# Two-layer graph network: x loaded in 32x32 squares, lr transposed two tiles at once, the diagonal and some transformed conv weights on GpSimd

## The chip, the cores and the metric

The kernel runs on one core of a Trainium2 chip. The metric is the device time of one execution in microseconds; before the change the median of three runs is 416.21 us (416.19 to 416.26). PE is the matrix engine, DVE the vector engine, ACT the scalar engine, POOL is GpSimd, SP is the engine that issues most DMAs.

## The reference, cut to what matters

The inputs are `x` (32 graphs, 256 nodes, 128 features) and a 0/1 adjacency `adj` (32 x 256 x 256). Two layers follow each other, each with a residual and a LayerNorm over the features.

```python
# layer 0, per graph
h      = relu(bn1(conv1(xc)))                    # 1x1 conv over nodes, xc is x transposed
x_conv = relu(bn2(conv2(h)) + xc)                # 17 taps along the nodes
s      = x @ w_se.T + b_se                       # 3 numbers per node
A      = exp(-squared_distance(s, s)) * adj
x_nmp  = A @ relu(x @ w_msg.T + b_msg)
gi, gh = concat(x_conv, x_nmp) @ w_ih.T + b_ih, x @ w_hh.T + b_hh
r, z   = sigmoid(gi_r + gh_r), sigmoid(gi_z + gh_z)
y      = x + (1 - z) * tanh(gi_n + r * gh_n) + z * x
x1     = layernorm(y)
# layer 1
h      = (1 + eps) * x1 + adj @ x1
out    = layernorm(x1 + relu(h @ W1 + b1) @ W2 + b2)
```

## The kernel before, in words

The 32 graphs are worked on in 16 pairs (512 nodes, four tiles of 128), held with the features on the partitions. One program per engine is written out by hand; engines meet through semaphores only, so the order of calls in each engine's block is the order of work. A prologue builds the weights, a loop of 15 iterations (`i` = 0 to 14) runs the pairs as a pipeline, and a tail finishes pairs 14 and 15. "Even" and "odd" below are the parity of `i`. In iteration `i` the kernel takes pair `i` through the gates, finishes layer 1 of pair `i-1`, stores pair `i-2`, computes the messages of pair `i+2` and transposes x and runs the first conv of pair `i+3` (`head(i)`, none from `i` = 13 on).

*x.* `load_x` (SP, L411) loads a pair with one DMA, nodes on the partitions. `turn_x` (PE, L1363) transposes its four tiles into PSUM, `copy_x` (ACT, L590) copies PSUM twice, rounded to `x_hi` and as it is to `xT`, and `split_x` (DVE, L855) writes the remainder `x_lo`, reading PSUM and `x_hi`. Products at fp32 accuracy are three matmuls (hi by hi, lo by hi, hi by lo).

*The first conv* of pair `i+3` (`first_conv`, PE, L1390) needs `x_lo`, and a bank that is free when ACT has copied a point product (`copy_minus`, L645), in even iterations that of point -1/2; `first_conv_out` (ACT, L596) then writes its hidden rows, which the neighbour products of even iterations wait for.

*The second conv* works on pairs of pairs. Its 17 taps are transformed to weights at the points 1, -1, 2, -2, 1/2, -1/2 and infinity; each point is a product (`point_minus`, `point_plus`, L1295 to L1326) with the hidden rows combined likewise (`v_...`, DVE). DVE joins the products (`conv_pair`, L918, `conv_sum`, L930). In the prologue the weights come in waves of transposes into PSUM, ACT's rounded copy (`copy_wave`, L729) and DVE's remainder (`split_wave`, L861). Weights at +-1 (`u_unit`) and +-1/2 (`u_half`, L1098 to L1105) are formed by DVE ahead of their transposes; weights at +-2 by PE alone, eight matmuls with scaled identities in each of two waves (`mix_wave`, L1354). The batch norm's scale (L1077 to L1084) is in the prologue too: DVE, one power on GpSimd (L486), three small steps on DVE.

*Messages and distances.* `messages` (PE) leaves x times the message and s weights in PSUM; `message_out` (DVE, L957) adds the biases in two steps (`s_nat`, then `msg_pre`). `build_lr` (GpSimd, L491) writes, for each tile, 24 columns for the left and 24 for the right factor of the distance product, 128 columns a tile; `turn_lr` (PE, L1421) transposes the four tiles, `copy_rows` (ACT, L622) copies left and right, `distances` (PE, L1438) multiplies, ACT takes the exponential, `mask` (DVE, L982) multiplies by the adjacency.

*Adjacency.* adj is loaded in 32x32 squares by four DMAs a pair; `turn_adj` (DVE, L972) transposes the squares in one instruction. After the mask, `adj_diagonal` (DVE, L989) adds 1 + eps to the diagonal, for layer 1's product (`aggregate`, PE, L1503).

*DVE's list.* At the end of an iteration: `new_gate` (L1002, waits for ACT's reset gate), `message_out`, a split, `ln2_residual` (L1049, L1054, waits for PE's output product `gin_out`). At the start of the next: `state_out` (L1010; waits for GpSimd's `d`, L554), the statistics of both LayerNorms, `turn_adj`, `split_x`, `conv_pair`, `mask`, `adj_diagonal`. PE meanwhile: `gin_out`, `turn_lr`, a point product, `turn_y` (waits for `state_out`), `distances`, `turn_x`, a point product, the x gates, `first_conv`, in even iterations one more point product, then the neighbour products (L1483, `neighbours`, wait for the mask). GpSimd: `scale_shift` (L519, one power of LayerNorm), `build_lr`, `add_b2`, `d`.

Of the kernel before, what the change touches and what calls it, by code (L numbers as in the profile page):

```python
# [13 lines left out]
def build_program(nc, x, adj, w_se, b_se, conv1_w, bn1_g, bn1_b, bn1_m, bn1_v, conv2_w, bn2_g, bn2_b, bn2_m,  # L14
# [30 lines left out]
    SQ = 32  # L45
    assert D == P and M == P and HID == 2 * P and TAPS == 17 and PAIRS % 2 == 0 and PAIRS >= 6
# [37 lines left out]
    x_pairs = x.rearrange("(i b) (m p) d -> i m b p d", b=BP, p=2)  # L84

# [4 lines left out]
    with ExitStack() as ctx:  # L90
# [41 lines left out]
        bmsg_row = sb("bmsg_row", [P, D])  # L132
        bse_row = sb("bse_row", [P, 3])
# [6 lines left out]
        x_nat = [sb(f"x_nat{k}", [P, BP, 2, D]) for k in range(NAT_RING)]  # L140
# [15 lines left out]
        msg_pre = sb("msg_pre", [P, TILES, D])  # L156
        msg = [sb(f"msg{k}", [P, TILES, D]) for k in range(2)]
        s_nat = sb("s_nat", [P, TILES, 3])
        s_sq = sb("s_sq", [P, TILES, 3])
        lr = sb("lr", [P, TILES, P], F32R)  # L160
# [32 lines left out]
        x1 = sb("x1", [P, TILES, D])  # L193

# [38 lines left out]
        u_ready = sem("u_ready")  # L233
        w_turned = sem("w_turned")
# [52 lines left out]

        x_ready = sem("x_ready")
        s_ready = sem("s_ready")
# [3 lines left out]
        adj_diag_ready = sem("adj_diag_ready")  # L293
# [33 lines left out]
        x1b_ready = sem("x1b_ready")  # L327
        tail_rstd = sem("tail_rstd")
# [63 lines left out]

        def turn_bank(k):
            return {1: GNH, 2: GR}.get(k, A1)
# [15 lines left out]
        def _(sp):  # L410
            def load_x(k):  # L411
                if k >= NAT_RING:
                    sp.wait_ge(x_turned, k - NAT_RING + 1)
                sp.dma_start(x_nat[k % NAT_RING][:], x_pairs[k]).then_inc(x_loaded[k % NAT_RING], 16)
# [46 lines left out]
        def _(pool):  # L461
# [14 lines left out]
            for dst, vector in ((bse_row, b_se), (bmsg_row, b_msg), (b2_row, b2), (eps_col, eps)):  # L476
                pool.dma_start(dst[:], vector.partition_broadcast(P)).then_inc(rows_loaded, 16)

            pool.memset(lr[:].bitcast(F32), 0.0).then_inc(consts_ready, 1)
            pool.wait_ge(consts_ready, 2)  # L480
            pool.memset(lr[:, :, 18:24].bitcast(F32), 1.0).then_inc(consts_ready, 1)
            pool.memset(lr[:, :, S_PAD + 12:S_PAD + 18].bitcast(F32), 1.0).then_inc(consts_ready, 1)
            pool.wait_ge(consts_ready, 4)
# [7 lines left out]
            def build_lr(k):  # L491
# [4 lines left out]
                pool.wait_ge(s_ready, k + 1)  # L496
                pool.tensor_tensor(s_sq[:], s_nat[:], s_nat[:], ALU.mult)
# [84 lines left out]
        def _(act):  # L582
# [170 lines left out]
            copy_x(2)  # L753
            v_first(0, 1)
            copy_minus(0, 0)
            copy_rows(0)
            shift_x(0)
            shift_x(1)
            copy_wave(4)
# [955 lines left out]
```

## Time and profile before

| | us |
|---|---|
| median of three runs | 416.21 (416.19 to 416.26) |
| the profiled execution: time, and its span | 416.19, 414.40 |
| PE busy | 392.8 (95% of the span) |
| DVE busy | 347.0 (84%) |
| ACT busy | 251.8 (61%) |
| POOL busy | 132.0 (32%) |
| chain of work that ended last | PE 63%, DVE 21%, ACT 5%, POOL 4% of the span |

The span is what the profile covers; the rest of an execution's time lies around it. Busy time counts an instruction from its start to its modelled end; PE's instructions overlap, so a group's mean duration is more than the distance from one to the next. "Idle before" is the time in which the engine had nothing running before an instruction, with the engine that ended it. The granted clock of PE is at its full level all through.

### The profile page before, as it was taken

The page shows a single profiled execution, that of the slowest core. Times are in us where ns is not written, and L with a number is a line of the kernel's source. Part 1 is how long each engine was busy: PE and PEld are TensorE (multiplying, and loading weights), DVE is VectorE, ACT ScalarE, POOL GpSimd, SP SyncE. Part 2 cuts the span into 40 slices and gives each one's busy share as a digit, 9 for nine tenths or more (in the row PEclk, how much of TensorE's full clock was granted, in tenths as well). Part 3 has the DMA queues.
Part 4 walks back from the last instruction along what each step waited for, and adds up shares of the span by engine and source line. Part 5 has one row for each costly group of instructions (what it writes and reads, how often), then busy time and mean ns, then how long its engine had stood idle before and what let it go on. Part 6 is the DMA issues. An engine that isn't in the chain of part 4 may idle for free.

```text
span 414.4 us, 7015 instructions
## 1 busy us (share of the span) xinstructions
PE 392.8 (95%) x2382; PEld 343.9 (83%) x2382; DVE 347.0 (84%) x761; ACT 251.8 (61%) x479; POOL 132.0 (32%) x306
## 2 busy tenths in 40 slices
PE   6999978999999999999999999999999999999784
PEld 6899767888888898888888898888889888888553
DVE  6799978698969989698969989698969988695886
ACT  2566366567675667557675768556765766547253
POOL 5132021251415123241414214241514315270224
PEclk9999999999999999999999999999999999999998
DMA  8802002030301203030301203020110202000001
GB/s 231 215 26 69 9 20 59 2 77 27 76 27 49 55 2 97 5 78 25 78 27 36 67 2 77 27 51 28 33 44 1 70 8 52 25 4 25 2 25 51
DMA packets 44361, 19.47 MB, mean 47 GB/s; under 512 B 34547, under 2 KB 44166, under 8 KB 44198
## 3 DMA queue, kind: packets, MB, share of 16 engines
q1 hardware_dynamic: 44030, 17.77, 16.2%
q10 hardware_dynamic: 168, 1.12, 0.8%
q0 software_dynamic: 128, 0.13, 0.3%
q8 instruction: 19, 0.31, 0.3%
q14 instruction: 16, 0.13, 0.1%
HBM read 14.82 MB, written 4.19 MB: 46 GB/s over the span
## 4 chain that ended last, share of the span: by engine, by line
PE 63%; DVE 21%; ACT 5%; issue 4%; POOL 4%; DMA 1%; POOLq 0%; DVEq 0%; ACTq 0%
PE ps L1483 13%; PE ps L1278 11%; PE ps L1280 11%; PE ps L1279 11%; PE ps L1537 4%; POOL d L554 3%; DVE adjT L979 2%; PE ps L1526 2%; PE ps L1417 2%; PE ps L1524 2%; PE ps L1525 2%; DVE st L1022 1%; DMA late<-in_L_gnn_conv_w_dram 1%; DVE st L1028 1%; DVE yT L1015 1%
## 5 line engine op out<-in xcount | busy, mean ns | idle before, releaser
L1278 PE MATMUL ps<-v_hi,w_hi 128*128 128x256 f32 x272 | 81.7, 301 | 1.9 <-DVE v_lo L911 1.7
L1279 PE MATMUL ps<-v_lo,w_hi 128*128 128x256 f32 x272 | 77.5, 285 | 0.0
L1280 PE MATMUL ps<-v_hi,w_lo 128*128 128x256 f32 x272 | 77.4, 284 | 0.0
L554 POOL TENSOR_TENSOR d<-xT,n_t 128x512 f32<-128x512 f32 x15 | 22.8, 1523 | 107.5 <-ACT n_t L675 107.5
L1278 PEld LDWEIGHTS ps<-v_hi,w_hi 128*128 128x128 f32 x272 | 51.3, 189 | 3.8 <-DVE v_lo L911 1.9
L1279 PEld LDWEIGHTS ps<-v_lo,w_hi 128*128 128x128 f32 x272 | 51.4, 189 | 0.8
L1280 PEld LDWEIGHTS ps<-v_hi,w_lo 128*128 128x128 f32 x272 | 51.4, 189 | 0.0
L530 POOL TENSOR_TENSOR late<-x,b_row 128x512 f32<-128x512 f32 x14 | 18.2, 1302 | 74.4 <-DVE v_t L877 51.6
L1483 PE MATMUL ps<-amask,msg 128*128 128x256 f32 x128 | 30.8, 384 | 3.3 <-issue 2.4
L939 DVE SCALAR_TENSOR_TENSOR yc<-m_pm,ls,yc 128x512 f32<-128x512 f32 x48 | 33.8, 747 | 0.0
L1537 PE MATMUL ps<-gin,hidden 128*128 128x128 f32 x256 | 31.5, 276 | 0.6 <-ACT hidden L716 0.4
L1483 PE MATMUL ps<-adjT,x 128*128 128x256 f32 x128 | 30.4, 380 | 0.9 <-DVE x L1210 0.9
L1537 PEld LDWEIGHTS ps<-gin,hidden 128*128 128x128 f32 x256 | 30.0, 192 | 1.3 <-ACT hidden L849 0.6
L1005 DVE SCALAR_TENSOR_TENSOR u<-r_t,ghn 128x512 f32<-128x512 f32 x15 | 10.4, 692 | 24.7 <-ACT r_t L669 24.7
L1483 PEld LDWEIGHTS ps<-amask,msg 128*128 128x128 f32 x128 | 23.1, 190 | 9.0 <-issue 6.5
L632 ACT ACTIVATE ps<-ps 128x1024 f32<-128x1024 f32 x16 | 16.1, 1008 | 21.9 <-PE ps L1447 21.9
L643 ACT ACTIVATE v_hi<-v_t 128x552 fp32r<-128x552 f32 (+1 forms) x32 | 19.6, 612 | 15.7 <-DVE v_t L877 15.0
L1483 PEld LDWEIGHTS ps<-adjT,x 128*128 128x128 f32 x128 | 24.1, 190 | 4.7 <-DVE x L1210 1.0
L911 DVE TENSOR_TENSOR v_lo<-v_t,v_hi 128x552 fp32r<-128x552 f32 (+1 forms) x32 | 21.2, 662 | 5.6 <-ACT v_hi L643 5.4
L724 ACT ACTIVATE late<-late,shift,rstd 128x128 f32<-128x128 f32 x60 | 24.6, 488 | 1.1 <-POOL shift L525 1.1
L523 POOL TENSOR_TENSOR rstd<-var,minus_half 128x8 f32<-128x8 f32 (+1 forms) x16 | 24.5, 1530 | 0.0
L669 ACT ACTIVATE r_t<-ps,b_rs 128x512 f32<-128x512 f32 x15 | 10.3, 690 | 23.2 <-PE ps L1280 23.2
(202 smaller groups left out, 1067.9 us busy)
## 6 DMA issues: line engine op xcount, KB each, us to landing
adj_sq<-in_adj_dram SPq DMA_DIRECT2D x64, 128.0 KB, 2.8
x_nat<-in_x_dram SPq DMA_DIRECT2D x16, 256.0 KB, 2.7
out_dram<-late SPq DMA_DIRECT2D x15, 256.0 KB, 2.2
late<-in_L_gnn_conv_w_dram ACTq DMA_DIRECT2D x1, 1088.0 KB, 5.6
ih_nat<-in_L_gnn_w_ih_dram SPq DMA_DIRECT2D x1, 384.0 KB, 4.0
gin<-in_L_gnn_W_dram SPq DMA_DIRECT2D x2, 128.0 KB, 3.3
out_dram<-late SPq DMA_DIRECT2D x2, 128.0 KB, 1.7
hh_nat<-in_L_gnn_w_hh_dram SPq DMA_DIRECT2D x1, 192.0 KB, 8.0
```

Of the source, the lines that this page charges most:

```text
L523: pool.tensor_tensor(rstd[:, slots], var[:, slots], minus_half[:, slots], ALU.pow).then_inc(ln_rstd, 1)
L530: pool.tensor_tensor(x1b, x1[:], b2_row[:].unsqueeze(1).to_broadcast([P, TILES, D]), ALU.add)\
L554: pool.tensor_tensor(d[:], xT[i % T_RING][:], n_t[:], ALU.subtract).then_inc(d_ready, 1)
L643: act.activation(v_hi[:, vs, :], v_t[:, vs, :], ACT.Copy).then_inc(v_hi_ready, 1)
L724: ins = act.activation(out_tile(i)[:, t, :], y2[:, t, :], ACT.Identity, bias=shift[:, TILES + t:TILES + t + 1], scale=rstd[:, TILES + t:TI ...
L911: dve.tensor_tensor(v_lo[:, vs, :], v_t[:, vs, :], v_hi[:, vs, :].bitcast(F32), ALU.subtract)\
L939: ins = dve.scalar_tensor_tensor(sums(q, p1), pm, ls[:, p1, a:a + 1], sums(q, p1), ALU.mult, ALU.add)
L1278: pe.matmul(dst, w_hi[:, block_, :], moving_hi, start=start, stop=False)
L1279: pe.matmul(dst, w_hi[:, block_, :], moving_lo, start=False, stop=False)
L1280: return pe.matmul(dst, w_lo[:, block_, :], moving_hi, start=False, stop=stop)
L1483: ins = pe.matmul(ps[:, bank, k * N:(k + 1) * N].rearrange("c (p n) -> c p n", p=2), stationary[:, 2 * k + t, :], columns, start=(t == 0), ...
L1537: ins = pe.matmul(ps[:, bank, t * P:(t + 1) * P], hidden[:, h, t * P:(t + 1) * P], gin2[:, h, :], start=(h == 0), stop=(h == 1))
```

## The change

Five edits. (1) From pair 4 on (`NATURAL` = 4) x is loaded in 32x32 squares by four DMAs and transposed by one DVE instruction from SBUF to SBUF, at the end of the iteration before the one that uses it; ACT then copies once, ahead of the exponential, and DVE's remainder reads two SBUF tiles. (2) `lr` is 64 columns a tile, so that one PE transpose takes two tiles, and ACT copies four pieces. (3) `message_out` is one DVE step over messages and s together. (4) The diagonal is added by GpSimd, after y of the pair; the adjacency of even pairs and of the last pair is transposed at the end of the iteration before. (5) In the prologue the weights at +-1/2, and those at +-2 of the later two of four groups, are formed by GpSimd and transposed by PE; one `mix_wave` and DVE's four sums for +-1/2 go, and waves 4 and 5 move.

```diff
-        x_nat = [sb(f"x_nat{k}", [P, BP, 2, D]) for k in range(NAT_RING)]
+        x_in = [sb(f"x_in{k}", [P, T]) for k in range(NAT_RING)]
...
-        lr = sb("lr", [P, TILES, P], F32R)
+        lr = sb("lr", [P, TILES, 2 * S_PAD], F32R)
...
+        u_double, parts_double = ([tile[:, k * N:(k + 1) * N].rearrange("o (i g) -> o i g", g=2) for k in range(2)]
+                                  for tile in (z_t, r_t))
...
@@ sync: load_x @@
+                else:
+                    for at in range(P // SQ):
+                        dst = tile[at * SQ:(at + 1) * SQ].rearrange("n (p r c) -> n p r c", p=2, c=SQ)
+                        sp.dma_start(dst, x_squares[k, at]).then_inc(loaded, 16)
...
@@ gpsimd: prologue @@
+            def scaled_parts(parts, taps, square, step):
+                for k in range(2):
+                    ins = pool.tensor_scalar(parts[k], taps[:, :, :, 2 + k], square, 0.0, ALU.mult, ALU.add)
+                ins.then_inc(step, 1)
+            def whole_parts(parts, taps, step):
+                pool.wait_ge(step, 1)
+                for k in range(2):
+                    ins = pool.tensor_tensor(parts[k], parts[k], taps[:, :, :, k], ALU.add)
+                ins.then_inc(step, 1)
+            def both_signs(weights, parts, alpha, step, ready):
+                pool.wait_ge(step, 2)
+                pool.tensor_scalar(weights[1], parts[1], alpha, 0.0, ALU.mult, ALU.add).then_inc(step, 1)
+                pool.wait_ge(step, 3)
+                pool.tensor_tensor(weights[0], parts[0], weights[1], ALU.subtract).then_inc(step, 1)
+                pool.wait_ge(step, 4)
+                pool.tensor_tensor(weights[1], parts[0], weights[1], ALU.add).then_inc(ready, 1)
+            pool.wait_ge(conv2_loaded, 16)
+            pool.wait_ge(u_ready, 1)
+            scaled_parts(parts_double, late_taps, 4.0, double_step)
             pool.wait_ge(bn_var, 1)
             pool.tensor_tensor(bn_r[:], bn_t[:], minus_half[:, 0:2], ALU.pow).then_inc(bn_rsqrt, 1)
+            whole_parts(parts_double, late_taps, double_step)
+            both_signs(u_double, parts_double, 2.0, double_step, double_ready)
             pool.wait_ge(bn_ready, 1)
...
             build_lr(0)
+            pool.wait_ge(u_ready, 2)
+            scaled_parts(parts_half, all_taps, 0.25, half_step)
+            whole_parts(parts_half, all_taps, half_step)
+            both_signs(u_half, parts_half, 0.5, half_step, half_ready)
...
@@ gpsimd: loop, behind d @@
+                pool.wait_ge(y_ready, i + 1)
+                if i == 0:
+                    pool.wait_ge(eps_ready, 1)
+                adj_diagonal(i)
...
@@ scalar: copy_x, copy_rows @@
+                if k >= NATURAL:
+                    act.wait_ge(x_squared, k - NATURAL + 1)
+                    act.activation(x_hi[k % RING][:], xT[k % T_RING][:], ACT.Copy).then_inc(x_hi_ready, 1)
+                    return
...
-                act.activation(left[:], ps[0:S_ROWS, GNH, :], ACT.Copy)
-                act.activation(right[:], ps[S_PAD:S_PAD + S_ROWS, GNH, :], ACT.Copy).then_inc(rows_ready, 1)
+                for n, tile in enumerate((left, right)):
+                    for t in range(2):
+                        at = (2 * t + n) * S_PAD
...
@@ vector @@
+            def turn_x(k):
+                dve.wait_ge(x_loaded[k % NAT_RING], 16 * x_transfers(k))
+                squares = x_in[k % NAT_RING][:].rearrange("n (p b r) -> n b p r", p=2, b=BP)
+                dve.transpose(xT[k % T_RING][:].rearrange("c (b p r) -> c b p r", b=BP, p=2), squares).then_inc(x_squared, 1)
...
-                dve.tensor_tensor(s_nat[:].rearrange("c (k t) f -> c k t f", k=2), msg_tiles[:, :, :, P:P + 3],
-                                  bse_row[:].unsqueeze(1).unsqueeze(1).to_broadcast([P, 2, 2, 3]), ALU.add)\
-                    .then_inc(s_ready, 1)
...
-            dve.scalar_tensor_tensor(parts_half[0], taps[:, :, :, 2], 0.25, taps[:, :, :, 0], ALU.mult, ALU.add)
-            dve.scalar_tensor_tensor(parts_half[1], taps[:, :, :, 3], 0.25, taps[:, :, :, 1],
-                                     ALU.mult, ALU.add).then_inc(tap_terms, 1)
+            split_wave(4)
             conv_pair(0, 0)
-            dve.wait_ge(tap_terms, 2)
-            for k, alpha in enumerate((-0.5, 0.5)):
-                ins = dve.scalar_tensor_tensor(u_half[k], parts_half[1], alpha, parts_half[0], ALU.mult, ALU.add)
-            ins.then_inc(u_ready, 1)
-            split_wave(4)
...
-                turn_adj(i)
+                if i == 0 or not even:
+                    turn_adj(i)
                 if head(i) is not None:
                     split_x(head(i))
...
                 mask(i)
-                adj_diagonal(i)
...
+                if not even or i == PAIRS - 2:
+                    turn_adj(i + 1)
                 new_gate(i)
...
+                if i + 1 < PAIRS and head(i + 1) is not None:
+                    turn_x(head(i + 1))
                 if i >= 1:
                     ln2_residual(i)
...
             conv_second(last)
-            turn_adj(last)
             state_out(last - 1)
...
@@ tensor @@
-                for t in range(TILES):
-                    ins = pe.transpose(ps[:, GNH, t * P:(t + 1) * P], lr[:, t, :].bitcast(F32), ident[:])
+                for k in range(BP):
+                    two_tiles = lr[:].bitcast(F32).rearrange("c (k t) f -> c k (t f)", k=BP)[:, k, :]
+                    ins = pe.transpose(ps[:, GNH, k * P:(k + 1) * P], two_tiles, ident[:])
...
             pe.wait_ge(msgse_ready, 1)
-            mix_wave(4, (2, 3))
+            pe.wait_ge(double_ready, 1)
+            turn_wave(4)
...
                 if i == 0:
+                    pe.wait_ge(half_ready, 1)
+                    pe.wait_ge(w_split, 5)
+                    turn_wave(5)
                     pe.wait_ge(h1_ready, 3)
                     turn_wave(6)
                 distances(i)
-                if head(i) is not None:
+                if head(i) is not None and head(i) < NATURAL:
                     turn_x(head(i))
```

## Rows read from the trace of the kernel before

**Rows 1.** PE's timeline: iterations 4, 5, 13, 14 (start us, us, engine, line, idle before in brackets)

```profile
128.05 0.66 PE L1500 MATMUL ps<-ident,yT 128*128 128x128 f32 x4
133.43 0.47 PE L1399 MATMUL ps<-x_hi,conv_hi 128*128 128x512 f32 x1 [0.23 <-ACT m_minus L649]
133.96 0.40 PE L1401 MATMUL ps<-x_hi,conv_lo 128*128 128x512 f32 x1
136.03 1.89 PE L1483 MATMUL ps<-amask,msg 128*128 128x256 f32 x8
158.28 1.97 PE L1483 MATMUL ps<-amask,msg 128*128 128x256 f32 x8 [0.17 <-issue]
345.84 1.97 PE L1483 MATMUL ps<-amask,msg 128*128 128x256 f32 x8 [0.69 <-issue]
369.14 1.89 PE L1483 MATMUL ps<-amask,msg 128*128 128x256 f32 x8
```

**Rows 2.** the chain of waits, at the start of iteration 14 (start us, us, what)

```profile
361.96 0.70 DVE yT L1015
362.71 0.66 PE ps L1500 x4
```

**Rows 3.** DVE's timeline: iterations 4, 5 and 13

```profile
125.72 0.69 DVE L1054 TENSOR_TENSOR late<-ps,late 128x512 f32<-128x512 f32 x1 [0.38 <-PE ps L1537]
150.11 0.69 DVE L1054 TENSOR_TENSOR late<-ps,late 128x512 f32<-128x512 f32 x1 [0.56 <-PE ps L1537]
156.97 1.21 DVE L987 TENSOR_TENSOR amask<-ps,adjT 128x1024 f32<-128x1024 f32 x1
338.33 0.69 DVE L1054 TENSOR_TENSOR late<-ps,late 128x512 f32<-128x512 f32 x1 [0.56 <-PE ps L1537]
```

**Rows 4.** ACT's and POOL's timeline, iteration 4

```profile
129.41 1.01 ACT L632 ACTIVATE ps<-ps 128x1024 f32<-128x1024 f32 x1 [2.07 <-PE ps L1447]
130.49 1.65 POOL L523 TENSOR_TENSOR rstd<-var,minus_half 128x8 f32<-128x8 f32 x1
134.55 1.06 ACT L605 ACTIVATE hs<-ps,bn_shift,bn_scale 128x256 f32<-128x256 f32 x2
```

**Rows 5.** DVE's and PE's timeline, last iteration and tail

```profile
380.35 0.69 DVE L1005 SCALAR_TENSOR_TENSOR u<-r_t,ghn 128x512 f32<-128x512 f32 x1 [2.93 <-ACT r_t L669]
384.42 1.23 DVE L979 STREAM_TRANSPOSE adjT<-adj_sq 128x1024 f32<-128x1024 f32 x1
387.10 0.63 PE L1500 MATMUL ps<-ident,yT 128*128 128x128 f32 x4 [1.38 <-DVE yT L1015]
```

**Rows 6.** POOL's and DVE's timeline where both run: the end, and the start

```profile
404.27 1.41 POOL L564 TENSOR_TENSOR late<-x,b_row 128x256 f32<-128x256 f32 x2 [1.44 <-DVE late L1054]
405.14 0.57 DVE L1034 TENSOR_TENSOR half<-st 128x4 f32<-128x4 f32 x1
11.53 0.16 DVE L1084 TENSOR_TENSOR bn_shift<-cols,bn_t 128x2 f32<-128x2 f32 x1
```

**Rows 7.** POOL's timeline: what its operations take

```profile
22.29 0.36 POOL L515 TENSOR_SCALAR lr<-lr 128x12 fp32r<-128x12 f32 x2
22.60 0.39 POOL L536 CAST gin_hi<-gin 128x256 fp32r<-128x256 f32 x1
149.07 1.28 POOL L554 TENSOR_TENSOR d<-xT,n_t 128x512 f32<-128x512 f32 x1 [8.67 <-ACT n_t L675]
```

**Rows 8.** PE's and DVE's timeline in the start, 23 to 36 us

```profile
23.20 0.71 PE L1359 MATMUL ps<-yT,late 128*128 128x256 f32 x2
26.67 0.58 PE L1399 MATMUL ps<-x_hi,conv_hi 128*128 128x512 f32 x1
28.61 0.75 DVE L895 SCALAR_TENSOR_TENSOR ev<-g 128x552 f32<-128x552 f32 x1
32.12 0.73 DVE L911 TENSOR_TENSOR v_lo<-v_t,v_hi 128x552 fp32r<-128x552 f32 x1
35.23 0.39 PE L1278 MATMUL ps<-v_hi,w_hi 128*128 128x256 f32 x1
```

More of the change, by code:

```diff
@@ L233, in build_program @@
         u_ready = sem("u_ready")
+        double_step = sem("double_step")
+        double_ready = sem("double_ready")
+        half_step = sem("half_step")
+        half_ready = sem("half_ready")
         w_turned = sem("w_turned")
@@ L390, in build_program, with wait_xT, x_transfers @@
         STEPS = 6
+        def wait_xT(engine, k):
+            if k < NATURAL:
+                engine.wait_ge(xT_ready, k + 1)
+            else:
+                engine.wait_ge(x_squared, k - NATURAL + 1)
+        def x_transfers(k):
+            return sum(1 if j < NATURAL else P // SQ for j in range(k % NAT_RING, k + 1, NAT_RING))
         def turn_bank(k):
@@ L411, in load_x @@
             def load_x(k):
-                if k >= NAT_RING:
-                    sp.wait_ge(x_turned, k - NAT_RING + 1)
-                sp.dma_start(x_nat[k % NAT_RING][:], x_pairs[k]).then_inc(x_loaded[k % NAT_RING], 16)
+                before = k - NAT_RING
+                if before >= NATURAL:
+                    sp.wait_ge(x_squared, before - NATURAL + 1)
+                elif before >= 0:
+                    sp.wait_ge(x_turned, before + 1)
+                tile, loaded = x_in[k % NAT_RING], x_loaded[k % NAT_RING]
+                if k < NATURAL:
+                    sp.dma_start(tile[:].rearrange("m (b p d) -> m b p d", b=BP, p=2), x_pairs[k]).then_inc(loaded, 16)
+                else:
+                    for at in range(P // SQ):
+                        dst = tile[at * SQ:(at + 1) * SQ].rearrange("n (p r c) -> n p r c", p=2, c=SQ)
+                        sp.dma_start(dst, x_squares[k, at]).then_inc(loaded, 16)
             def load_adj(i):
@@ L619, in relu_msg @@
                     act.wait_ge(xn_done, k - 1)
-                act.activation(msg[k % 2][:], msg_pre[:], ACT.Relu).then_inc(msg_ready, 1)
+                act.activation(msg[k % 2][:], msg_pre[:, :, 0:P], ACT.Relu).then_inc(msg_ready, 1)
             def copy_rows(i):
@@ L774, in _ @@
                 if i == 0:
+                    copy_wave(5)
                     copy_wave(6)
+                elif head(i) is not None:
+                    copy_x(head(i))
                 exponential(i)
@@ L1219, in _ @@
             mask(last)
-            adj_diagonal(last)
             dve.wait_ge(agg_done, last - 1)
@@ L1371, in turn_x @@
                     pe.wait_ge(x_ready, k)
[L1372 to L1373 removed]
                 for t in range(TILES):
[L1375 removed]
+                    ins = pe.transpose(ps[:, turn_bank(k), t * P:(t + 1) * P], x_in[k % NAT_RING][:, t * P:(t + 1) * P],
                                        ident[:])
@@ L1511, in aggregate @@
                 if bank == A1:
-                    if head(i + 1) is not None:
-                        pe.wait_ge(x_ready, head(i + 1) + 1)
-                    elif i >= 1:
+                    if i == 0:
+                        pe.wait_ge(x_ready, NATURAL)
+                    else:
                         pe.wait_ge(y2_ready, i)
@@ L1604, in _ @@
                 distances(i)
-                if head(i) is not None:
+                if head(i) is not None and head(i) < NATURAL:
                     turn_x(head(i))
```

92 lines of the change are left out of this document (51 added, 41 removed).

## The prediction, made before the changed kernel ran

> **What bounds the kernel.** I read the busy table, PE's timeline over whole iterations, the chain of waits, and DVE's timeline where PE waits. The table makes it look simple: PE is busy 95% of the span, so every transpose taken off PE would come off the time. PE's timeline says no. An even iteration (4) runs from its turn of y at 128.05 to the neighbour products at 136.03, 7.98 us; iteration 14, also even but with no x left to turn and no first conv, takes 6.43 (362.71 to 369.14) [rows 1, 2]. The first conv itself is 0.53 to its third product and some 0.25 for that one, 0.78 [rows 1]. So 7.98 - 6.43 - 0.78 = 0.77 us of iteration 4 is the x turn plus PE's wait for m_minus ahead of the first conv, which the row names [rows 1].
>
> An odd iteration is another matter. Iteration 13 has neither x turn nor first conv, and yet PE stands 0.69 us ahead of the neighbour products [rows 1]; iteration 5 has both and still stands 0.17. What they wait for is DVE's list: the second residual (L1054), which needs PE's output product, then state, statistics, adjacency transpose, x split, pair sums, mask. In iteration 5 it runs from 150.11 to the mask's end at 158.18, and the products start at 158.28 [rows 1, 3]; in iteration 13 they start 7.51 us behind L1054 (338.33, 345.84), in iteration 5 8.17, the difference being the x split. The reader should see that in an odd iteration DVE sets the next product, and PE's transposes are covered.
>
> **The change, part by part.** The sum is made against the profiled execution's 416.19 us (span 414.40, 1.79 around it); the median of the runs is 416.21.
>
> *Odd iterations: 0.* None of the DVE steps above goes: the adjacency transpose stays ahead of the x split there, and the diagonal that leaves DVE stood behind the mask. PE's saved turns of x and lr become a longer wait for amask.
>
> *Even iterations 2 to 12, six of them: -0.70 each, -4.2.* The adjacency transpose of an even pair moves to the end of the iteration before, where DVE waits for the reset gate (in iteration 14 it stands 2.93 us there, against 1.23 for the transpose [rows 5]). So m_minus comes over a microsecond earlier, PE's wait goes, and with the x turn the 0.77 could go whole. What is late next: the neighbour products also wait for the hidden rows of the first conv (L605, done 134.55 + 1.06 = 135.61, 0.42 ahead of need [rows 1, 4]). These stand on ACT behind LayerNorm 1, which waits for GpSimd's power (130.49, 1.65 us [rows 4]). The x split now reads two SBUF tiles and can hold that power back by about half a microsecond; I get 135.33 in place of 136.03. Bounds: 0.5 and 0.77 each, -3.0 to -4.6.
>
> *lr two tiles at once: 0.* It stands just ahead of the turn of y, which the chain enters from DVE's yT (361.96 + 0.70, then 362.71 [rows 2]); PE arrives earlier and waits longer. ACT copies the rows in four pieces rather than two, but copies x once rather than twice, and before the exponential it stands 2.07 us [rows 4].
>
> *DVE's turn of x.* Half an adjacency transpose, 1.23 / 2 = 0.62 [rows 5]; it goes ahead of L1054, where DVE stands 0.38 in one parity and 0.56 in the other [rows 3], and the joined message sum gives back about 0.1. Nearly covered: 0 to +0.15 in six iterations; I take 0, since the state update behind it waits for GpSimd's d too.
>
> *Diagonal on GpSimd: 0 in the loop.* 1.28 us, the price of d [rows 7], from y's end; GpSimd's next step needs DVE's statistics, some two microseconds later. The x loads become four issues each on SP, but are asked for three pairs ahead.
>
> *Tail: -1.2.* The last adjacency transpose (384.42, 1.23) stands between PE's output product and yT, and PE stands 1.38 us for that yT [rows 5]. It moves in front of the 2.93 us wait. Bounds: -1.0 to -1.6.
>
> *Start: +2.7.* Three steps. (a) The double weights run on GpSimd around the power for the batch norm. A small DVE operation with two SBUF inputs takes 0.16 alone, 0.57 when GpSimd is inside an addition: it waits for its end [rows 6]. Three such operations (to L1084, done at 11.69) now meet additions of 0.70 (two in 1.41 [rows 6]): two nearly whole, the third in part, +1.3; 0 if each slips between, 2.0 if none does. Hidden rows, point products and messages all stand behind it. (b) lr's first build ends at 22.65 [rows 7]; it now waits for the whole message sum (0.69 in place of 0.16) and meets more two-input DVE work: 22.65 + 1.3 + 0.9 = 24.9. (c) Only then come the half weights: four additions of 1.28 and three one-input operations on 128x512. The trace has no one-input operation of that size: a cast of half the columns takes 0.39 [rows 7], so 0.39 to 0.78 each; I take 0.65, twice the columns being nearer twice the time. With hand-overs 5.1 + 1.95 + 0.3 = 7.35. In that stretch DVE has six operations with two SBUF inputs (from L895, 28.61, to L911, 32.85, without the message sum 3.5 us [rows 8]), taken in turns with GpSimd's: 24.9 + 7.35 + 3.5 = 35.7. One more turn, copy and two splits, 2.2, and the point products that began at 35.23 [rows 8] begin at 37.9: +2.7. PE's eight matmuls saved (23.20 to 26.67, 3.47 us, against four transposes of some 0.45) and DVE's four sums end up inside this wait. Lower bound: no meeting, and the half weights there when PE comes, 3.0 won less 1.8 because their first wave is turned later, -1.2. Upper: 2.0 in (a), 0.78 in (c), +3.8.
>
> Of the one-input operations the Trainium skill (GPSIMD Engine Reference, section 4.1 Engine selection) says that they run roughly at line rate, while it advises against elementwise work there. An estimate from its 1.2 GHz is 0.43 each; by it the sum would be 412.8.
>
> **Sum:** 416.19 - 4.2 - 1.2 + 2.7 = 413.5 us.
>
> **Rivals.**
> *The start costs nothing (0.21).* Half weights ready when PE wants them, start -1.2: 409.6. For it: GpSimd is idle between its two builds. Against: the two-input row of 0.57.
> *PE's time counts in full (0.06).* 80 transposes (twelve pairs of x, two for each lr) at about 0.115 (0.77 less the wait of some 0.3, over four) and 3.0 in the start, 12.2 off: 404.0. For it the 95%; against it iteration 13.
> *The half weights are much slower (0.13).* Place: GpSimd's seven operations. The taps are read 17 words apart, which no GpSimd row shows. At 1.8 times 7.35 us the list ends 5.9 later: 419.4. It decides from about 2.7 us more, where the start eats the loop's and the tail's gain.
> *DVE's turn of x shares GpSimd's port (0.07).* Place: behind the new gate. It would wait for d (149.07 + 1.28 = 150.35), and L1054, due at 150.11, would start at 150.97; in the other parity about 1.3 late, as d itself comes behind DVE's split. Twelve such delays of about 1.1: 413.5 + 13 = 426.5. The trace has no transpose beside a long GpSimd operation, so it can't be excluded; it decides if the two ever exclude each other. The Trainium skill (SBUF — State Buffer, section Who interferes with whom) says that a DVE instruction with one SBUF input outside the two-port modes does not contend; no row here shows that for a transpose.
>
> **How the numbers follow.** My case has 0.53, 0.05 of which lies within 0.2% (0.8 us, about what a measurement can tell; the three runs lie within 0.07). Faster: 0.48 + 0.21 + 0.06 = 0.75. Same: 0.05 + 0.02 of the slow half weights = 0.07. Slower: 0.11 + 0.07 = 0.18. The range reaches from the free start, 409.6 with 0.4 for the loop's bound, to the start's upper bound with the loop's lower one, 416.19 - 3.0 - 1.0 + 3.8 = 416.0, and 1.0 on for half weights a little slower: 409.2 to 417.0.
>
> **What would show it.** Right: in even iterations no idle ahead of the first conv and 7.2 to 7.4 us from turn of y to neighbour products; in odd ones a wait for amask grown to 0.6 to 0.8 with L1054 to products still 8.2; the turn of y in the tail without the 1.38; PE idle by several us near 32 to 37. Wrong: odd iterations shorter than 8.0 on that stretch, bn_shift done before 12.2, the half weights done before 33, or a DVE transpose well over 0.7 beside GpSimd's d.

## The result, and the profile after

The changed kernel takes 418.72 us (median of 4 runs, 418.33 to 419.42); the kernel before 416.21. Ratio 1.0063, 95% interval 1.0048 to 1.0078: slower by 2.5 us, where 413.5 (409.2 to 417.0) was forecast. The profiled execution took 418.9 with a span of 417.1. Its page, busy time and granted clock in 40 slices:

```profile
PE 387.0 (93%) x2290; PEld 337.9 (81%) x2290; DVE 345.0 (83%) x737; ACT 252.6 (61%) x499; POOL 179.5 (43%) x337
...
PEclk9997898999999999999999999999999999999999
```

PE has less to do than before and is busy for a smaller share; slices 4, 5 and 7, from 31 to 73 us, stand below full speed.

Read the trace by the turn of y, once in each iteration. It splits the difference into three parts, from the two PE timelines:

| stretch | before | after | difference | forecast |
|---|---|---|---|---|
| span's start to turn of y, iteration 1 | 58.29 | 66.23 | +7.94 | +2.7 |
| from there to turn of y, iteration 13 | 282.12 | 278.49 | -3.63 | -4.2 |
| from there to the span's end | 73.99 | 72.38 | -1.61 | -1.2 |

The ends of the first row are PE's turns of y of iteration 1, before and after:

```profile
58.29 0.60 PE L1500 MATMUL ps<-ident,yT 128*128 128x128 f32 x4
66.23 0.60 PE L1585 MATMUL ps<-ident,yT 128*128 128x128 f32 x4
```

The loop and the tail did nearly what was said; the start lost almost three times its term. First the loop and the tail, on the engines' timelines of the changed kernel (start us, us, engine, line; idle before in brackets):

```profile
135.40 0.66 PE L1585 MATMUL ps<-ident,yT 128*128 128x128 f32 x4 [0.26 <-DVE yT L1104]
139.99 0.40 PE L1483 MATMUL ps<-x_hi,conv_hi 128*128 128x512 f32 x1
142.81 0.45 PE L1568 MATMUL ps<-amask,msg 128*128 128x256 f32 x1
...
155.91 1.28 POOL L626 TENSOR_TENSOR d<-xT,n_t 128x512 f32<-128x512 f32 x1 [9.06 <-ACT n_t L762]
156.26 0.70 DVE L946 STREAM_TRANSPOSE xT<-x_in 128x512 f32<-128x512 f32 x1
156.96 0.69 DVE L1143 TENSOR_TENSOR late<-ps,late 128x512 f32<-128x512 f32 x1
165.02 1.32 PE L1568 MATMUL ps<-amask,msg 128*128 128x256 f32 x5 [0.56 <-issue]
...
390.01 0.63 PE L1585 MATMUL ps<-ident,yT 128*128 128x128 f32 x4 [0.26 <-DVE yT L1104]
```

These answer to [rows 1, 3, 5]. Even iteration 4: no idle ahead of the first conv, and 7.41 us from turn of y to neighbour products in place of 7.98. Odd iteration 5: PE stands 0.56 us for the mask where it stood 0.17. Tail: PE stands 0.26 for yT, not 1.38.

Now the start. GpSimd's and DVE's timelines, against bn_shift done at 11.69 [rows 6]:

```profile
9.30 1.79 POOL L524 TENSOR_SCALAR r_t<-late 128x256 f32<-128x256 f32 x2 [3.53 <-DVE hidden L1162]
11.17 0.72 POOL L546 TENSOR_TENSOR bn_r<-bn_t,minus_half 128x2 f32<-128x2 f32 x1
11.92 0.82 DVE L1169 TENSOR_TENSOR bn_scale<-cols,bn_r 128x2 f32<-128x2 f32 x1 [1.35 <-POOL bn_r L546]
12.77 0.77 DVE L1171 TENSOR_TENSOR bn_t<-cols,bn_scale 128x2 f32<-128x2 f32 x1
13.58 0.16 DVE L1173 TENSOR_TENSOR bn_shift<-cols,bn_t 128x2 f32<-128x2 f32 x1
...
24.67 0.95 POOL L577 TENSOR_SCALAR lr<-lr 128x12 fp32r<-128x12 f32 x2
27.91 3.08 POOL L530 TENSOR_TENSOR adjT<-adjT,late 128x512 f32<-128x512 f32 x2
29.62 1.95 DVE L993 SCALAR_TENSOR_TENSOR ev<-g 128x552 f32<-128x552 f32 x1
31.61 0.74 DVE L973 SCALAR_TENSOR_TENSOR v_t<-ev 128x276 f32<-128x276 f32 x1
32.27 1.52 DVE L975 SCALAR_TENSOR_TENSOR v_t<-ev 128x276 f32<-128x276 f32 x1
33.56 1.35 POOL L539 TENSOR_TENSOR amask<-adjT,amask 128x512 f32<-128x512 f32 x1
33.71 2.56 DVE L1037 SCALAR_TENSOR_TENSOR yc<-m_pm,ls,yc 128x512 f32<-128x512 f32 x2
38.69 1.28 DVE L962 TENSOR_TENSOR w_lo<-ps,w_hi 128x512 fp32r<-128x512 f32 x2
```

The power stands behind two one-input operations, and then two small DVE operations (128x2) of 0.16 take 0.82 and 0.77 beside GpSimd's additions: bn_shift is done 2.05 later. lr is built at 25.6, the half weights at 34.9, and DVE's own work beside them is stretched: the three sums of hidden rows and the two conv sums (L993 to L1037) take 6.8 us, where the kernel before needs 3.1 for the same (from 28.61 on [rows 8]). The split that the point products wait for stands at 38.69, behind all that. PE's timeline shows what it does meanwhile:

```profile
34.97 1.24 PE L1438 MATMUL ps<-ident,amask 128*128 128x128 f32 x8 [1.93 <-POOL amask L539]
37.03 0.84 PE L1532 MATMUL ps<-right,left 24*128 24x256 f32 x4 [0.82 <-DVE msg_pre L1064]
39.52 0.88 PE L1438 MATMUL ps<-ident,hh_nat 128*128 128x128 f32 x3 [0.61 <-DVE w_lo L962]
40.05 0.56 PE L1363 MATMUL ps<-v_hi,w_hi 128*128 128x256 f32 x1
41.05 0.41 PE L1364 MATMUL ps<-v_lo,w_hi 128*128 128x256 f32 x1
41.26 0.41 PE L1365 MATMUL ps<-v_hi,w_lo 128*128 128x256 f32 x1
```

The point products begin at 40.05 (35.23 before, 37.9 forecast), and then each starts 0.21 after the last, not 0.12. The windows say why (length in us; busy us of PE, PEld, DVE, ACT, POOL with their instructions; the granted clock; DMA share and GB/s):

```profile
20.00:30.00 10.00, 8.21 (x64) 7.67 (x64) 7.22 (x13) 6.33 (x15) 7.56 (x16) 1.00 0.25 40
30.00:40.00 10.00, 6.64 (x44) 5.66 (x43) 9.90 (x16) 4.49 (x9) 8.90 (x18) 0.87 0.00 2
40.00:50.00 10.00, 10.00 (x55) 9.33 (x54) 7.74 (x13) 4.68 (x11) 0.00 (x0) 0.79 0.41 81
60.00:70.00 10.00, 8.09 (x44) 7.18 (x44) 6.62 (x18) 5.37 (x11) 4.10 (x5) 0.83 0.17 26
```

From 30 to 40 PE was busy 6.64 of 10 us (10.00 before), and TensorE fell to the lower of its two levels, 1.2 GHz: 0.87 is 2.6 us of that window at half speed, its end (single microseconds read 1.00 up to 37 and 0.50 from 38 on), and 0.79 is 4.2 us of the next one, 40.05 to 44.25, where products take 0.21. The 15 products and two gates here take 1.81 more than before. The same happens once more from 61.5 to 64.7, behind a wait of 1.90 for v_lo, for another 1.5. So +7.94 reads as: point products 4.82 late, lower level 3.3, and 0.2 won elsewhere. The prediction had a number for the first and none for the second.

### The profile page after: what moved, and what is told of

Its sections match the earlier page's. It is cut to its first block, busy times and chain, and to the rows that moved or that the text cites. A ratio compares the mean times of both kernels' runs of the same rounds, so it can differ in the third digit from the quotient of the medians.

```text
span 417.1 us, 6912 instructions
## 1 busy us (share of the span) xinstructions
PE 387.0 (93%) x2290; PEld 337.9 (81%) x2290; DVE 345.0 (83%) x737; ACT 252.6 (61%) x499; POOL 179.5 (43%) x337
## 4 chain that ended last, share of the span: by engine, by line
PE 64%; DVE 21%; issue 7%; ACT 3%; POOL 2%; DMA 1%; DVEq 0%; POOLq 0%
PE ps L1568 14%; PE ps L1363 12%; PE ps L1364 12%; PE ps L1365 12%; DVE yT L1104 2%; PE ps L1585 2%; DVE d L1102 2%; PE ps L1532 2%; DVE xT L946 2%; DVE v_lo L1009 2%; DVE late L1143 2%; PE ps L1501 2%; PE ps L1611 1%; PE ps L1609 1%; PE ps L1610 1%
## 5 line engine op out<-in xcount | busy, mean ns | idle before, releaser
L1363 PE MATMUL ps<-v_hi,w_hi 128*128 128x256 f32 x272 | 83.2, 306 | 2.8 <-DVE v_lo L1009 1.9
L1364 PE MATMUL ps<-v_lo,w_hi 128*128 128x256 f32 x272 | 78.8, 290 | 0.0
L1365 PE MATMUL ps<-v_hi,w_lo 128*128 128x256 f32 x272 | 78.8, 290 | 0.0
L1363 PEld LDWEIGHTS ps<-v_hi,w_hi 128*128 128x128 f32 x272 | 52.8, 194 | 5.8 <-DVE v_lo L1009 2.1
L1364 PEld LDWEIGHTS ps<-v_lo,w_hi 128*128 128x128 f32 x272 | 52.8, 194 | 0.8
L1365 PEld LDWEIGHTS ps<-v_hi,w_lo 128*128 128x128 f32 x272 | 52.9, 194 | 0.0
L1037 DVE SCALAR_TENSOR_TENSOR yc<-m_pm,ls,yc 128x512 f32<-128x512 f32 x48 | 35.0, 771 | 0.0
L598 POOL TENSOR_TENSOR adjT<-adjT,diag 128x512 f32<-128x512 f32 x16 | 20.3, 1270 | 26.1 <-DVE yT L1104 25.9
L785 ACT ACTIVATE x<-ps,shift,rstd 128x128 f32<-128x128 f32 x56 | 21.1, 457 | 15.5 <-POOL shift L587 15.5
L1568 PEld LDWEIGHTS ps<-adjT,x 128*128 128x128 f32 x128 | 24.2, 190 | 4.4 <-DVE x L1296 1.0
L585 POOL TENSOR_TENSOR rstd<-var,minus_half 128x8 f32<-128x8 f32 (+1 forms) x16 | 26.9, 1684 | 0.0
```

What stands on the lines that cost most here:

```text
L585: pool.tensor_tensor(rstd[:, slots], var[:, slots], minus_half[:, slots], ALU.pow).then_inc(ln_rstd, 1)
L598: pool.tensor_tensor(at, at, diag[:].unsqueeze(1).unsqueeze(1).to_broadcast([P, 2, BP, P]), ALU.add)\
L785: ins = act.activation(x1[:, t, :], ps[:, bank, t * P:(t + 1) * P], ACT.Identity, bias=shift[:, t:t + 1], scale=rstd[:, t:t + 1])
L1037: ins = dve.scalar_tensor_tensor(sums(q, p1), pm, ls[:, p1, a:a + 1], sums(q, p1), ALU.mult, ALU.add)
L1363: pe.matmul(dst, w_hi[:, block_, :], moving_hi, start=start, stop=False)
L1364: pe.matmul(dst, w_hi[:, block_, :], moving_lo, start=False, stop=False)
```

## The experiments

Two theories stood against each other. Mine: the loop's edits are good, and the start alone loses, by late weights and by TensorE's lower level. Rival: the loop's gain is the late start being caught up, or the clock falls for a reason that has nothing to do with PE's waits.

**Old head, changed loop** (old_head)

```diff
-            scaled_parts(parts_double, ...); whole_parts(...); both_signs(...)
-            scaled_parts(parts_half, ...); whole_parts(...); both_signs(...)
+            mix_wave(4, (2, 3))               # PE, double weights
+            dve.scalar_tensor_tensor(parts_half[0], ...)   # DVE, half weights, four of these
```

> The changed kernel with the weights of the head formed as before (minus twos by PE, halves by DVE, old order of the waves); x in squares, lr, diagonal and adjacency turn stay changed. Theory (the start alone loses: turn of y of iteration 1 stood at 58.29 before and 66.23 after, +7.94, while the loop behind it gave 3.6 and the tail 1.6): the start comes back to within 0.5 of before, turn of y (1) at 57.8 to 58.8, and the time is 416.2 - 5.2 = 411.0, between 410.4 and 411.8. Rival (the loop's gain is only the late start being caught up, since a loop that starts late has its loads and its DVE list further ahead): the gain shrinks with the start, 413 to 416.

Measured: 413.05 us, ratio 0.9909 (0.9883 to 0.9936). The loop's stretch from turn of y 3 to 13 is 232.14, as in the changed kernel (232.12), against 235.20 before: the gain does not depend on the start, and the rival falls, though the time alone lies in its range. But turn of y (1) stands at 59.99, not 58.8, and the time is 2 over the 411.0, since the lower level came here too, in iteration 1 (windows of this kernel):

```profile
50.00:60.00 10.00, 8.10 (x49) 7.55 (x48) 7.21 (x11) 5.58 (x11) 2.56 (x2) 0.83 0.17 27
60.00:70.00 10.00, 7.91 (x30) 5.78 (x29) 7.56 (x20) 5.49 (x11) 4.38 (x15) 0.83 0.24 54
```

Single runs of the kernel before show it as well: beside 416.1 at a mean granted clock of 0.997 stand 417.9 at 0.992 and 419.2 at 0.988. Times of this kernel have to be compared with the clock beside them.

**The new head alone** (head_only)

```diff
 # the kernel before, with the changed kernel's weights and order of waves alone
-            mix_wave(4, (2, 3))
+            pe.wait_ge(double_ready, 1)
+            turn_wave(4)
```

> The kernel before with nothing changed but the weights of the head (GpSimd, new order of the waves). Theory: the start's +7.94 stands alone, 416.2 + 7.9 = 424.1, between 423 and 425; the batch norm's shift is done near 13.7 in place of 11.7, half weights near 35, and the granted clock falls below 0.9 between 30 and 45. Rival (lr in two transposes and the joined message sum make up part of the late start): 419 to 422.

Measured: 422.51 us (420.2 to 423.62), ratio 1.0118 (1.0082 to 1.0153). The one run at a clock of 0.998 took 420.2, so +4 without the lower level and +5 to +7 with it (five runs, at 0.985). The windows of the profiled run give 0.82 from 30 to 40 and 0.84 from 40 to 50, as expected, and 0.83 from 70 to 80, which was not. The median lies between the theory's 423 and the rival's 422, so it does not decide between them; the sign and the place are right.

**The power first** (power_first)

```diff
-            pool.wait_ge(u_ready, 1)
-            scaled_parts(parts_double, late_taps, 4.0, double_step)
             pool.wait_ge(bn_var, 1)
             pool.tensor_tensor(bn_r[:], bn_t[:], minus_half[:, 0:2], ALU.pow).then_inc(bn_rsqrt, 1)
+            pool.wait_ge(bn_ready, 1)
+            scaled_parts(parts_double, late_taps, 4.0, double_step)
             whole_parts(parts_double, late_taps, double_step)
```

> The changed kernel with GpSimd's power for the batch norm ahead of all of the double weights, which wait for the batch norm's shift. Theory (the two-input operations on DVE wait for GpSimd's, 0.82 and 0.77 in place of 0.16, and the power stands behind two one-input operations): the shift is done near 11.7 in place of 13.74, first build of lr and the half weights each about 2 earlier, the point products begin near 38.0 in place of 40.05; 418.7 - 2.0 = 416.7, and 415.0 if the low clock of TensorE goes too. Rival (the seven operations only move: they meet the hidden rows' even and odd sums between 13 and 20, and lr's build is no earlier): 418.3 to 419.

Measured: 417.46 us, but from 415.75 to 419.73 over 12 runs, ratio 1.0011 (0.9988 to 1.0033). The spread follows the clock (0.991 and 0.977 at its ends), so the size of the gain is left to a kernel that holds the clock, below. In the profiled run (0.83 from 20 to 30) the shift is done at 11.92, as the theory said, but lr at 24.65, the half weights at 34.29 and the point products at 39.41 are 1.0, 0.6 and 0.6 earlier and not 2: most of the gain is lost again on the way.

**Transposes in PE's waits** (fillers)

```diff
+            def keep_busy(count):
+                pe.wait_ge(pm_ready, 1)
+                for _ in range(count):
+                    pe.transpose(ps[:, GNI, 0:P], ident[:], ident[:])
```

> The changed kernel with 31 transposes of the identity into a free bank of PSUM in the three waits of PE between 33 and 40; nothing reads them. Theory (TensorE was granted its lower level, 0.79 of the clock between 40 and 50 and 0.83 between 60 and 70, because it had stood idle for long): the products from 40 on go at 0.12 to 0.13 each in place of 0.22, neighbour products of iteration 0 at 46.7 in place of 48.53, and 418.7 - 1.8 = 416.9, or 415.4 if the second low stretch goes with the first. Rival (the clock falls for another reason, such as DVE and GpSimd busy at once): the low clock stays and the time is 418.7 or some tenths more.

Measured: 416.72 us, from 415.49 to 420.25, ratio 0.9999 (0.9974 to 1.0023). In the profiled run, at 415.58, every window from 20 to 100 has 1.00, and the neighbour products of iteration 0 start at 46.67, as the theory said. The first low stretch was PE's wait. Runs at a mean clock down to 0.982 say that a low stretch still came in some; which one they do not show, and the second is the likely one. So the next kernels fill iteration 1 too.

**Held clock: old head** (steady)

```diff
+                    if i == 1:
+                        pe.wait_ge(pm_ready, 3)
+                        keep_busy(CV, 15)
                     point_minus(ahead, 0)
...
+                    pe.wait_ge(h1_ready, head(i))
+                    pe.wait_ge(minus_copied, 4)
+                    keep_busy(CV, 10)
...
+                    point_bank_free(i)
+                    keep_busy(GNI, 7)
```

> Old head, changed loop (the kernel of old_head), and 32 transposes of the identity that nothing reads in PE's three waits of iteration 1: 15 ahead of its first point product, 10 ahead of its first conv, 7 ahead of its neighbour products. Theory (what spreads these runs over several us is TensorE's lower level, which follows PE's waits; old_head had it from 56 to 60 and from 66 to 70, some 3 us): no slice below 1.00 between 20 and 380, every run within 0.3 of the others, and 414.5 less about 3.3 = 411.2. Rival (the lower level is not tied to those waits): runs spread from 411 to 414.5 as in old_head.

Measured: 410.99 us (three runs within 0.12, one at 411.56), ratio 0.9868 (0.9846 to 0.9891): 5.2 us faster than before, and faster than either kernel. The 32 transposes that do nothing cost no time that shows, and hold the clock (windows of this kernel):

```profile
50.00:60.00 10.00, 9.74 (x72) 8.91 (x71) 8.01 (x15) 5.59 (x11) 2.57 (x2) 1.00 0.14 22
60.00:70.00 10.00, 9.77 (x55) 8.17 (x54) 8.28 (x21) 6.94 (x13) 4.36 (x15) 1.00 0.27 59
```

This is also the yardstick: the loop's and the tail's gain, 3.6 + 1.6, with nothing lost in the start. (Its profiled run is the one at 411.56, and loses 0.6 there: turn of y of iteration 1 at 58.92.)

**Held clock: double weights on GpSimd, power first, half weights on DVE** (double_steady)

```diff
-            mix_wave(4, (2, 3))
+            pe.wait_ge(double_ready, 1)
+            turn_wave(4)
```

> As steady, but the weights at plus and minus two are formed by GpSimd, with the batch norm's power ahead of them and the rest behind the batch norm's shift; the half weights stay on DVE. Theory (in the start PE was busy without a gap from 23 to 48, so its eight matmuls for the double weights, 1.7 for the later four-matmul groups against four transposes of 0.45, count): 1.3 off, 409.9. Rival (DVE's list sets the start, and its two-input operations meet GpSimd's between 12 and 18): no gain or up to 1.5 slower, 411.2 to 412.7.

Measured: 413.92 us, ratio 0.9941 (0.9923 to 0.9958), 2.9 over steady; the rival was right, and by more than it said. PE's and DVE's timelines:

```profile
30.63 0.39 PE L1365 MATMUL ps<-v_hi,w_hi 128*128 128x256 f32 x1 [3.08 <-DVE w_lo L958]
...
29.88 0.69 DVE L958 TENSOR_TENSOR w_lo<-ps,w_hi 128x512 fp32r<-128x512 f32 x1
```

PE's saved matmuls became a wait of 3.08 for the split of that same wave, which on DVE stands behind the four half sums; and behind the wait the clock fell (0.83 from 30 to 40), so that the clock was not held here. How much of the 2.9 is the one and how much the other was not tried apart.

**Held clock: half weights alone on GpSimd** (half_steady)

```diff
-            dve.scalar_tensor_tensor(parts_half[0], taps[:, :, :, 2], 0.25, taps[:, :, :, 0], ALU.mult, ALU.add)
...
+            scaled_parts(parts_half, all_taps, 0.25, half_step)
+            whole_parts(parts_half, all_taps, half_step)
+            both_signs(u_half, parts_half, 0.5, half_step, half_ready)
```

> The kernel of steady with the half weights alone formed by GpSimd (waves 5 to 7 in the changed order), double weights by PE as before, and the same 63 transposes. Theory (with the batch norm's chain and lr undisturbed, the list of seven begins at 22.7 and ends near 32, and DVE still splits three waves behind the message sum and the pair sums): 2 to 3 over steady, 413 to 414; point products at plus and minus two begin near 38 in place of 35.6. Rival (the half weights are hidden, all of the start's loss came from the double weights): 411.0 to 411.6.

Measured: 414.57 us, ratio 0.9951 (0.9933 to 0.9968), 3.6 over steady, 0.6 past the theory's upper end, with the clock at 1.00 in every window from 20 to 100; the rival falls. DVE's timeline, first of this kernel and then of steady:

```profile
28.47 0.69 DVE L957 TENSOR_TENSOR w_lo<-ps,w_hi 128x512 fp32r<-128x512 f32 x1 [4.29 <-ACT w_hi L814]
...
30.49 1.41 DVE L968 SCALAR_TENSOR_TENSOR v_t<-ev 128x276 f32<-128x276 f32 x1
31.82 1.52 DVE L970 SCALAR_TENSOR_TENSOR v_t<-ev 128x276 f32<-128x276 f32 x1
...
37.72 1.27 DVE L957 TENSOR_TENSOR w_lo<-ps,w_hi 128x512 fp32r<-128x512 f32 x2
```

```profile
28.88 0.69 DVE L953 TENSOR_TENSOR w_lo<-ps,w_hi 128x512 fp32r<-128x512 f32 x1
...
30.24 0.45 DVE L964 SCALAR_TENSOR_TENSOR v_t<-ev 128x276 f32<-128x276 f32 x1
30.61 0.44 DVE L966 SCALAR_TENSOR_TENSOR v_t<-ev 128x276 f32<-128x276 f32 x1
30.96 1.41 DVE L1028 SCALAR_TENSOR_TENSOR yc<-m_pm,ls,yc 128x512 f32<-128x512 f32 x2
```

This is the heart of the loss. Where DVE formed the half weights before, it now stands idle for 4.29 us, waiting for ACT's copy of the wave that follows. With the sums in the list (steady) that split starts at 28.88, without them at 28.47. The work that was taken off DVE had cost 0.4 at most. What comes in its place is dear: two sums of hidden rows take 2.9 in place of 0.9 beside GpSimd, the two conv sums behind them 2.0 in place of 1.4, and two waves are split at the end of the list, so that the point products begin at 39.05 (36.01 in steady). From 28.47 to 38.99 DVE has no gap: it became the bound of this stretch, and the transposes in PE's waits are not what holds it up. How much of the 3.6 is the stretched sums and how much the late splits was not tried apart.

**Held clock: the changed kernel, and with the power first** (after_steady, pf_steady)

```diff
+                    keep_busy(GNI, 16)        # ahead of wave 5; 7 ahead of the distances, 8 ahead of wave 7
+                    # and the three of iteration 1; pf_steady has the order of power_first too
```

> The changed kernel with both sets of transposes that nothing reads: 31 in PE's waits between 33 and 40, 32 in its three waits of iteration 1. Theory (3.3 of the changed kernel's loss is TensorE's lower level): no slice below 1.00 between 20 and 380, every run within 0.5 of the others at 415.5. Rival (the lower level comes back elsewhere): spread to 418 and more.

> As after_steady, with GpSimd's power ahead of the double weights and the rest of them behind the batch norm's shift. Theory (the batch norm's chain, 2.05 later in the changed kernel, is on the path): 2.0 less than after_steady, 413.5. Rival (the additions then meet the sums and pair sums between 14 and 18, 1.3 of delay in double_steady, so less is won): 414.2 to 415.5.

Measured: 415.76 us (415.62 to 416.46), ratio 0.9978 (0.9960 to 0.9996), and 414.78 us (414.52 to 415.62), ratio 0.9959 (0.9941 to 0.9976). The first holds full speed from 20 on, as the theory said, though its runs lie 0.8 apart, and its profiled run has a low stretch earlier, behind a wait of PE from 12.2 to 14.5 that was not filled:

```profile
10.00:20.00 10.00, 7.69 (x32) 6.46 (x31) 7.14 (x14) 5.11 (x11) 5.49 (x9) 0.83 0.96 228
```

That one cost next to nothing: turn of y of iteration 1 stands at 63.02, in fillers, at 1.00 there, at 62.92. With the clock held the point products still begin at 40.10, where the changed kernel has 40.05: their delay is not the clock's. The power's place is worth 1.0, not 2.0: the rival's reading. GpSimd's timelines, with the power first and without:

```profile
10.01 1.02 POOL L543 TENSOR_TENSOR bn_r<-bn_t,minus_half 128x2 f32<-128x2 f32 x1 [4.27 <-DVE bn_t L1166]
24.00 0.95 POOL L577 TENSOR_SCALAR lr<-lr 128x12 fp32r<-128x12 f32 x2
```

```profile
11.25 0.72 POOL L546 TENSOR_TENSOR bn_r<-bn_t,minus_half 128x2 f32<-128x2 f32 x1
24.78 0.36 POOL L577 TENSOR_SCALAR lr<-lr 128x12 fp32r<-128x12 f32 x2
```

The power comes 1.24 earlier, but lr's build ends at 24.95 and 25.14, nearly the same: the additions now meet DVE's sums from 14 to 18, which take 3.7 us in place of 2.4.

**The loop's edits undone one by one** (oh_adj_back, oh_x_pe, oh_diag_dve), in the kernel of old_head. Each has one run, and is read by the stretch from turn of y 3 to 13 and the tail behind it, where nothing of the start counts.

```diff
-                if i == 0 or not even:
-                    turn_adj(i)
+                turn_adj(i)
```

> Old head, changed loop, but DVE's turn of an even pair's adjacency back behind the state update (and the last one back in the tail). Read by stretches, turn of y of iteration 3 to that of 13 (before 235.20, old_head 232.14) and from there to the end of the span (73.99 and 72.34), so that the start does not matter. Theory (the even iteration's 0.61 came mostly from this move, since m_minus and the mask were late): 234.5 to 235.2, tail 73.5 to 74.0. Rival (it came from the x turn taken off PE): 232.1 to 232.8.

Measured: stretch 234.83, tail 73.5 (415.2 - 341.70), as the theory said.

```diff
-    NATURAL = AHEAD + 1
+    NATURAL = PAIRS
-                    turn_x(head(i + 1))       # DVE
```

> Old head, changed loop, but all of x turned by PE as before (one load each, two copies on ACT). Stretch from the turn of y of iteration 3 to that of 13, 232.14 in old_head and 235.20 before; tail 72.34. Theory (in even iterations PE sets the end once the adjacency turn has moved, so four transposes, 0.48 each, come back in five of them, less the 0.25 that the turn of y stands for DVE's yT behind DVE's turn of x): 233.3 to 234.5. Rival (the turn of x costs DVE what it saves PE): 232.1 or less.

Measured: stretch 234.58, tail 72.4, just past the theory's upper end. Either edit undone alone takes back 2.4 to 2.7 of the 3.06: neither is worth more than 0.6 without the other. PE's and DVE's timelines of iteration 4 show how, first with x on PE and then with the adjacency back:

```profile
131.61 0.69 DVE L946 TENSOR_TENSOR x_lo<-ps,x_hi 128x512 fp32r<-128x512 f32 x1 [1.03 <-ACT xT L667]
133.59 0.47 PE L1479 MATMUL ps<-x_hi,conv_hi 128*128 128x512 f32 x1 [0.22 <-ACT m_minus L727]
```

```profile
131.93 1.25 DVE L1066 STREAM_TRANSPOSE adjT<-adj_sq 128x1024 f32<-128x1024 f32 x1
135.04 0.47 PE L1477 MATMUL ps<-x_hi,conv_hi 128*128 128x512 f32 x1 [0.63 <-ACT m_minus L727]
```

DVE's split of x waits for ACT's two copies behind the exponential, or stands behind the adjacency turn; either way it begins 3.4 us behind the turn of y, as before the change, against 2.3 with both edits (137.68 in the changed kernel). Take away one, and the other holds m_minus, and PE's wait for it takes in what PE saved.

```diff
+                adj_diagonal(i)               # on DVE, behind mask(i)
```

> Old head, changed loop, but the diagonal back on DVE behind the mask. Same two stretches. Theory (DVE has 0.4 to 0.6 of slack ahead of the second residual and now turns x as well, 0.62): 232.1 to 233.5 and tail within 0.3 of 72.34. Rival (DVE is the bound of the odd iterations, so 1.2 more in each of ten counts whole): 238 and more.

Measured: stretch 232.17, tail 72.6. The diagonal's place is worth nothing in the loop and a quarter of a microsecond in the tail; the rival falls.

**The account**, added up in this order: before 416.2; loop and tail off, 411.0 (steady); half weights on GpSimd +3.6, 414.6; double weights on GpSimd with the power first +0.2, 414.8; power behind the doubles +1.0, 415.8; TensorE's lower level +3.0, 418.7. The two weight terms depend on the order: the doubles alone cost 2.9 over steady (double_steady, with a low stretch of its own), and the halves on top of them 0.9.

## Why the prediction was wrong, point by point

**Even iterations, -0.70 each: right, mis-sized.** 23.63 us for iteration 4 in place of 24.24, -0.61, inside its bounds of 0.5 and 0.77; but the other five even iterations give 0.51 or 0.52, just inside, and all six 3.2 for the 4.2. The price of the adjacency move and of the x turn was added up as if either counted by itself; the runs show that only the two together do.

**Odd iterations, 0: right.** Turn of y to neighbour products is 5.99 in iteration 5 before and after; the saved transposes went into the wait for the mask, 0.17 to 0.56 (0.6 to 0.8 said). The six odd iterations from 1 to 11 give 0.4 together, 0.24 of it iteration 7.

**lr in two transposes, 0: right in the loop.** PE reaches the turn of y earlier and stands 0.25 there, with DVE's turn of x or without it.

**DVE's turn of x, 0: right.** 0.70 where 0.62 was said, and it fills the idle time ahead of the second residual. The rival that it shares GpSimd's port is refuted: the turn at 156.26 runs its 0.70 inside GpSimd's d, from 155.91 to 157.19, and waits for nothing. That is what the Trainium skill says (SBUF — State Buffer, section Who interferes with whom): a DVE instruction with one SBUF input outside the two-port modes does not contend.

**Diagonal, 0: right. Tail, -1.2: -1.6,** its own outer bound.

**Start, +2.7: this is the step that failed,** in three places. *First*, the last piece of (c), "one more turn, copy and two splits, 2.2": from the half weights' end at 34.9 to the point products at 40.05 it took 5.1. The list of seven itself was rather faster than forecast (25.6 to 34.9, 9.3 for the 10.85 with its meetings): I put the meetings on GpSimd's list, at 3.5; they fell on DVE's, where the same five sums took 3.7 more. I followed the wave through PE and ACT and never asked what DVE had ahead of its splits: sums of hidden rows and conv sums that GpSimd had already stretched, the message sum, the biases, the pair of m_pm. With the half weights alone moved, the loss is 3.6 us. *Second*, I forecast that PE would stand idle by several us, and nothing in the sum stood for what that does to its clock; it was 3.0. *Third*, (a) was 2.05, its upper bound: the meetings came to 1.3, as forecast, and the other 0.8 is the power, which stood behind two of the new operations and which I had not counted; putting it first is worth 1.0. I also wrote that DVE's four sums, once gone, would end up inside the wait; that they had lain inside a wait before, and so cost 0.4, was the reading that would have told the sign. Of the 5.4 us by which the profiled run misses 413.5, 2.1 is the point products at 40.05 in place of 37.9 and 3.3 the lower level; what the loop fell short and what the tail and the rest of the start gave beyond the forecast cancel.

None of the rivals was this one. "Half weights much slower" came near the time with its 419.4, but that is luck: it wanted a list that takes 1.8 times 7.35, 13.2 us, and the list took 9.3. Its condition, the taps read 17 words apart, does show, in the two one-input operations that read them (last section).

## What to carry to other kernels

Before work is moved off a busy engine, look at what that engine does at that place: a gap behind the work means that moving it wins nothing. Then follow the result to its last consumer, through every queue it stands in, and count what the new neighbour does to the two-input operations it runs beside. And where PE stands still more than it did, look for a second price in its clock, and try to hold it with transposes that nothing reads if the wait can't be closed; here they turned runs that spread over 1.7 us (old head) into runs within 0.7, and 413.05 into 410.99.

## What the runs showed of the hardware

The lower level does not come in every run of the same kernel. The two stretches of it in the changed kernel cost 1.8 and 1.5 us: 128x256 products start 0.21 apart in place of 0.12. The one between 10 and 20 in after_steady cost 0.1. They came behind PE's waits (33 to 40 and 59.1 to 61 in the changed kernel), and with both of those filled with transposes all ten runs had a mean clock of 0.993 or more, where the four of the changed kernel had 0.987 at most. A wait alone does not decide it: the profiled run before stood 1.68 us for v_lo at 52.8 and stayed at 1.00.

A DVE operation with two SBUF inputs beside GpSimd's additions took 1.52 in place of 0.44 (128x276), and one of 128x2 0.82 in place of 0.16. GpSimd's one-input operation on 128x512 took 0.62 at its shortest, in half_steady, and 0.98 beside DVE's sums in the changed kernel. The Trainium skill (GPSIMD Engine Reference, section 4.1 Engine selection) has such operations near line rate. I had estimated 0.43 by it; the row gives half as much again at its shortest. The same operation on 128x256 took 0.41 in the changed kernel (L535, at 13.61), so the 256 columns more cost 0.21, half of the 0.43, and by this estimate some 0.2 is a fixed price of each operation. The two that read the taps 17 words apart took 1.11 each, though DVE stood idle for most of them (24.2 to 28.5):

```profile
23.60 2.22 POOL L524 TENSOR_SCALAR adjT<-late 128x512 f32<-128x512 f32 x2
29.04 0.62 POOL L535 TENSOR_SCALAR amask<-adjT 128x512 f32<-128x512 f32 x1
```
